# Clearing the inverse's PSUM banks on ScalarE and reordering the last score batches and the own-image products

### What is the reference?

```python
attn2 = softmax(q_landmarks @ k_landmarks.T)          # all 32 images, 12 heads
col, row = abs(attn2).sum(-1), abs(attn2).sum(-2)
z = attn2.T / (max(col) * max(row))                   # one scale for everything
for _ in range(6):
    xz = attn2 @ z
    z = 0.25 * z @ (13 * I - xz @ (15 * I - xz @ (7 * I - xz)))
h = h + attn1 @ (z @ (attn3 @ v)) @ w_proj.T + b_proj
# then: layernorm, attention, layernorm, 8 experts with top-2 weights
```

### What was edited?

ScalarE writes the zeros (copies from the zeroed `idle` tile) into the inverse's four banks: three after its copy T9 and one after Q4. TensorE's four clearing products go, and it waits for the semaphore `cleared` instead. On TensorE, M5 moves ahead of B14, the values V0 come between B14 and B15, the own transposes A0 go from before B15 to behind B16, V1 behind M6, and M6 ahead of the Gram products. On ScalarE, the copy A0 moves behind X15 and A1 behind X17. TensorE starts with 16 more no-operations (125 for 109).

```diff
-PE_LEAD = 109
+PE_LEAD = 125
...
         PE_ORDER = ("E0 E1 E2 T0 W4 E3 T1 Q0 T2 E4 T3 S0 Q1 E5 S1 T4 E6 S2 T5 M0 Q2 M1 E7 S3 T6 E8 S4 T7 M2 "
-                    "Q3 M3 E9 S5 T8 S6 T9 M4 Q4 C0 B14 C1 C2 A0 B15 B16 B17 A1 M5 V0 V1 G0 G1 M6 G2 M7 M8 G3").split()
+                    "Q3 M3 E9 S5 T8 S6 T9 M4 Q4 M5 B14 V0 B15 B16 A0 B17 A1 M6 V1 G0 G1 G2 M7 M8 G3").split()
...
-        ACT_ORDER = ("T0 T1 Q0 T2 T3 X0 X1 Q1 T4 X2 X3 T5 X4 X5 Q2 T6 X6 X7 T7 X8 X9 Q3 T8 X10 X11 T9 X12 X13 Q4 X14 A0 "
-                     "X15 A1 X16 X17 V0 G0 G1 G2 G3").split()
+        ACT_ORDER = ("T0 T1 Q0 T2 T3 X0 X1 Q1 T4 X2 X3 T5 X4 X5 Q2 T6 X6 X7 T7 X8 X9 Q3 T8 X10 X11 T9 Z0 Z1 Z2 X12 X13 Q4 Z3 X14 "
+                     "X15 A0 X16 X17 A1 V0 G0 G1 G2 G3").split()
...
-            def clear(b):
-                mm(b[:, 0:NP * S], idle[:, 0:128], idle[:, 0:NP * S], start=True, stop=True)
...
             def own_at(pair):
                 pe.wait_ge(an_done, 2)
+                if pair == 0:
+                    pe.wait_ge(cleared, OWN - 1)
...
-            clear_inverse(OWN - 1)
+            pe.wait_ge(cleared, OWN)
...
+            def clear(s):
+                if s < 2:
+                    act.wait_ge(h_done, TILES)
+                else:
+                    act.wait_ge(*((xt_sb, TILES) if s == 2 else (qk_sb, QK_PIECES * len(CHUNKS))))
+                copy(inv_bank[s][:, 0:NP * S], idle[:, 0:NP * S]).then_inc(cleared, 1)
```

More of the change, by code:

```diff
@@ L309, in build @@
         an_done, at_ps, at_sb, gram_ps, gram_sb = sem("an_done"), sem("at_ps"), sem("at_sb"), sem("gram_ps"), sem("gram_sb")
+        cleared = sem("cleared")
         v_ps, v_sb, u_ps, u_sb = sem("v_ps"), sem("v_sb"), sem("u_ps"), sem("u_sb")
@@ L581, in sums @@
                        start=(pair == 0), stop=(pair == PAIRS - 1)).then_inc(cs_ps, 1)
[L583 to L591, removed]
             def own_rows(s):
@@ L637, in _ @@
             run(PE_ORDER, {"W": lambda n: fill(cs_bank, n), "E": embed, "T": turn, "Q": qk, "S": scores, "M": sums, "A": own_at, "G": own_gram, "V": own_v,
-                           "C": clear_inverse, "B": batch_scores})
+                           "B": batch_scores})
             pe.wait_ge(sub_done, len(BATCHES))
@@ L907, in own_u @@
                          u_bank[s][rows, 0:NP * DH].rearrange("p (a n) -> p a n", n=DH)).then_inc(u_sb, 1)
-            run(ACT_ORDER, {"T": turned, "Q": qk, "X": exp, "A": own_at, "V": own_v, "G": own_g})
+            def clear(s):
[4 more added lines that the diff above has]
+                copy(inv_bank[s][:, 0:NP * S], idle[:, 0:NP * S]).then_inc(cleared, 1)
+            run(ACT_ORDER, {"Z": clear, "T": turned, "Q": qk, "X": exp, "A": own_at, "V": own_v, "G": own_g})
             def inverse(t, k):
```

### Where does the old version spend its time?

The page is one execution under the profiler, slowest core; times in us unless marked ns, Lnnn a source line. Parts: engine busy times, 40 slices in busy tenths (PEclk is TensorE's granted clock), DMA queues, the critical chain, the costliest instruction groups (busy, mean ns, idle before and its releaser), DMA issues.

```text
span 178.8 us, 6392 instructions; the slowest of 8 cores (177.0 to 178.8 us)
## 1 busy us (share of the span) xinstructions
PE 166.8 (93%) x2734; PEld 147.0 (82%) x2734; DVE 94.5 (53%) x331; ACT 74.1 (41%) x206; POOL 48.3 (27%) x97
## 2 busy tenths in 40 slices
PE   5499899999999998999999999999989999999992
PEld 3279889987978777669999978879788999999982
DVE  0014437693993995856666636885542643333321
ACT  2000167528245483534333444661474444333320
POOL 8024314142242242516666507101400000000000
PEclk9999999999999999999999999999999999999997
DMA  4999999999200000000000028993000000000000
GB/s 84 210 299 287 336 243 243 264 310 335 110 2 0 4 0 2 4 5 4 0 0 0 0 77 283 272 302 134 0 4 0 2 5 0 4 0 4 0 4 26
DMA packets 8028, 17.23 MB, mean 96 GB/s; under 512 B 1724, under 2 KB 4296, under 8 KB 8008
## 3 DMA queue, kind: packets, MB, share of 16 engines
q1 hardware_dynamic: 7892, 16.89, 32.4%
q10 hardware_dynamic: 116, 0.06, 0.1%
HBM read 16.83 MB, written 0.11 MB: 95 GB/s over the span
## 4 chain that ended last, share of the span: by engine, by line
PE 44%; DVE 4%; ACT 2%; issue 1%; POOL 1%; POOLq 0%; DVEq 0%
PE ps L659 11%; PE ps L828 11%; PE ps L812 10%; PE ps L677 2%; PE ps L489 1%; PE ps L792 1%; PE ps L733 1%; PE ps L732 1%; PE ps L689 1%; PE ps L690 1%; ACT L1002 1%; PE ps L765 1%; PE ps L493 1%; DVE stat_sb L1128 1%; DVE qm_sb L1165 1%
## 5 line engine op out<-in xcount | busy, mean ns | idle before, releaser
L998 ACT ACTIVATE ht_sb<-ps,b1t_sb 128x148 f32<-128x148 f32 x48 | 15.8, 381 | 20.2 <-PE ps L812 17.1
L1236 DVE TENSOR_TENSOR ht_sb<-ht_sb,cb_sb 128x148 f32<-128x148 f32 x48 | 13.4, 311 | 20.0 <-ACT ht_sb L998 19.6
L812 PE MATMUL ps<-xm_sb,w1t_sb 64*128 64x148 f32 x288 | 20.7, 292 | 0.5 <-ACT ht_sb L998 0.5
L812 PEld LDWEIGHTS ps<-xm_sb,w1t_sb 64*128 64x128 f32 x288 | 18.7, 187 | 2.0 <-issue 1.4
L828 PE MATMUL ps<-ht_sb,w2t_sb 128*64 128x148 f32 x288 | 19.9, 291 | 0.0
L828 PEld LDWEIGHTS ps<-ht_sb,w2t_sb 128*64 128x64 f32 x288 | 17.9, 137 | 0.9 <-issue 0.9
L1303 POOL TENSOR_TENSOR v_sb<-x_sb,cst_sb 128x228 f32<-128x228 f32 x24 | 14.3, 626 | 11.8 <-PE ps L659 11.8
L1267 POOL TENSOR_TENSOR ex_sb<-ex_sb,rz_sb 114x304 f32<-114x304 f32 (+1 forms) x18 | 11.5, 639 | 22.1 <-DVE rz_sb L1062 22.1
L521 PE MATMUL ps<-wtok_sb,pt_oth_sb 128*126 128x192 f32 x96 | 17.1, 328 | 0.0
L521 PEld LDWEIGHTS ps<-wtok_sb,pt_oth_sb 128*126 128x126 f32 x96 | 15.6, 188 | 1.0 <-issue 0.9
L566 PEld LDWEIGHTS ps<-kt_sb,qm_sb 128*114 128x114 f32 x128 | 14.0, 180 | 2.0 <-issue 1.5
(11 more groups left out here) (165 smaller groups left out, 269.5 us busy)
## 6 DMA issues: line engine op xcount, KB each, us to landing
w1t_sb<-w SPq DMA_DIRECT2D x8, 576.0 KB, 11.2
w2t_sb<-w SPq DMA_DIRECT2D x8, 576.0 KB, 7.0
pt_oth_sb<-pat_oth SPq DMA_DIRECT2D x8, 378.0 KB, 9.4
wqk_sb<-wqk SPq DMA_DIRECT2D x4, 192.0 KB, 8.2
wtok_sb<-w_tok SPq DMA_DIRECT2D x3, 192.0 KB, 3.9
pickt_sb<-pick SPq DMA_DIRECT2D x1, 512.0 KB
wv_sb<-wv SPq DMA_DIRECT2D x4, 72.0 KB
wproj_sb<-wproj SPq DMA_DIRECT2D x1, 288.0 KB
```

Source lines behind the costliest of these rows:

```text
L812: last = mm(h_bank[hidden_bank(j + i)][:, 0:MC], w1t[rows, e, f // 2, c, :], xm[rows, c, :], start=(c == 0), stop=(c == KC - 1))
L998: nc.scalar.activation(ht[:, j % RING, :], h_bank[hidden_bank(j)][:, 0:MC], ACT.Gelu, bias=b1t[:, e, f:f + 1])\
L1236: VE.tensor_tensor(ht[:, j % RING, :], ht[:, j % RING, :], cb[:, j // FC, :], ALU.mult).then_inc(hc_done, 1)
```

### What were the times without the change?

| | |
|---|---|
| median of 3 runs (lowest, highest) | 180.66 us (180.59, 181.5) |
| the profiled execution's own time | 180.62 us |
| its span on the slowest core (cores 177.0 to 178.8) | 178.8 us |
| granted clock of the cores | 0.99 to 1.00 |
| PE busy, DVE busy, ACT busy, POOL busy | 166.8, 94.5, 74.1, 48.3 us |
| PE matmuls | 2734 |
| ScalarE copy of 128x228 out of PSUM (L856, x_sb), mean | 361 ns |
| first patch product on PE, and idle just before it, for a transfer of patches | 3.98 us, 0.72 us |
| next such wait, and the product that ends it | 2.35 us, 7.89 us |
| first product of the inverse on PE | 79.87 us |

### Did it help?

Change in run time: +0.74%.

| | before | after |
|---|---|---|
| median of 42 runs each | 180.7 us | 182.44 us |
| ratio after to before | | 1.0074, 95% interval 1.0057 to 1.009 |
| profiled execution, its own time | 180.62 us | 182.13 us |
| its span, slowest core (all cores) | 178.8 us (177.0 to 178.8) | 180.3 us (177.0 to 180.3) |
| granted clock of the cores | 0.99 to 1.00 | 0.972 to 1.000 |

The kernel became slower: by 1.74 us, or 0.96%, by the medians of all 42 runs, and by 0.74% by the ratio. The page of the kernel after, of its slowest core (core 5): the span, TensorE's busy time, and the row of the granted clock in 40 slices of 4.5 us.

A forecast was written before the change was run, and what follows sets the result against it. From 65 us to the inverse a dependency chain, not TensorE's work, was taken as the bound. About 0.5 us from the earlier last maximum and perhaps 0.1 from the last clearing product summed to about -0.5: 180.1 us, range 179.3 to 180.9.

The forecast's parts named there:

- What starts the last maximum earlier starts the inverse earlier: Chain before the inverse: an earlier last maximum starts the inverse earlier, and the TensorE-bound rest moves with it; about -0.5 us.
- The start of the last scores: TensorE, batch 15: with the own transposes behind batch 16 it starts at about 67.17 instead of 67.97, 0.8 us earlier.
- The last batch's maximum: VectorE, before the inverse: the last maximum moves from 70.99 to about 70.45 us.
- The clears fit into ScalarE's gaps: ScalarE: three clears at about 0.36 us fall into gaps, the fourth is off the path; about 0.1 us overrun would delay copies.
- The 16 added no-operations: TensorE's start: they lie where TensorE waits for patches anyway, so no cost was counted.
- The forecast start of batch 17: TensorE: 67.17 plus 1.62 for batches 15 and 16 plus about 0.9 for the transposes, given as 69.65 instead of 70.16.
- The last clearing product: TensorE, between the own products and the inverse: its removal gives perhaps 0.1 us.
- The way to a slower kernel that was named: Third Gram product, ahead of the last two column sums, waits for ScalarE's copy; holding the last sum 1 us gives 181.6 us.
- the shorter chain arrives in full: Behind the last maximum VectorE works without a break, so all of the 0.5 us should arrive at 76.98.

### Why was the prediction wrong?

The prediction said 180.1 us, 0.5 faster, with 0.08 for a clear slowdown; measured were 182.44 us and a ratio of 1.0074 (1.0057 to 1.009), above the range of 179.3 to 180.9.

**Main cause.** The new order on TensorE leaves it without work for 1.00 us ahead of the last column sum, and TensorE's granted clock then falls to half (1.2 GHz instead of 2.4) from about 75 to 85 us on about half of the cores: 141 of 280 core records of the changed kernel had a mean clock under 0.985, against 1 of 200 and 1 of 104 of the kernel before on two chips. A core that is hit in full needs 4.15 us instead of 2.89 from the maximum to the first product of the inverse, and 25.8 us instead of 23.7 for the inverse: 3.4 us lost for 0.62 won, so 2.8 us in all. The metric is the slowest of eight cores, and in each of the 35 runs compared at least two of eight were hit; the kernel's time rises by less than 2.8 us, because the cores differed before already, by up to 1.8 us in the profile. Adding two filler products (1.13 us) in this wait kept the clock on 64 of 64 core records and turned 1.0074 into 0.9942 (0.9914 to 0.9971). With the new order alone, the clearing products still on TensorE, the clock fell on 28 of 32 and the ratio was 1.0211 (1.0174 to 1.0247). With the clears alone on ScalarE, where TensorE has no wait there, it fell on 1 of 80 and the ratio was 1.0006. The Trainium skill, page "TensorE: Matmul & The Clock Gate", Part 1, says that a hardware monitor passes fewer clock pulses to the array according to how busy TensorE has been recently. The traces agree in that the fall comes with the stretch of the wait: TensorE was busy for 2.85 us of the 4 (72 to 76 us) in which the clock fell, and the granted clock was 0.50 behind it. They do not show what decides for one core: two cores of the same execution were busy for 2.78 us of those 4 and kept 1.00.

**The step that failed.** "What starts the last maximum earlier starts the inverse earlier, and the TensorE-bound rest of the kernel moves with it." The first half is true on cores that keep their clock (2.87 to 2.88 us from the maximum to the inverse, for 2.89 before). The second took TensorE's speed as given. The prediction counted what each move did for the chain, and not what it took away from TensorE between the chain's links: the loss of 3.4 us on a hit core stood in its sum at nothing, without a reason. The column sum M5 and the values V0, about 1.4 us of work, had stood behind the last scores, in the stretch in which TensorE depends on VectorE's and GpSimd's last batches; put ahead of batch 15, they left that stretch with waits of 0.22 and 1.00 us, where the kernel before had none behind its last scores.

**The steps that held.**
- The start of the last scores: 1.76 us after batch 14's start instead of 2.68, so 0.9 us earlier for a forecast 0.8. The last batch's maximum comes 0.63 us earlier for a forecast 0.54, and VectorE passes all of it on (11.07 us from batch 14 to the maximum of the sums for 11.69).
- The clears fit into ScalarE's gaps. They took 0.91 us for three and 0.36 for the fourth, for a forecast 0.36 each, and ScalarE's idle time ahead of the last chunk's copies is 0.49 us before and after.
- The 16 added no-operations lie in a wait for patches: on the slowest core TensorE still waited 0.24 us for the first of them in the changed kernel, where it had waited 0.72. Nor do they cause the fall: with 109 instead of 125 the clock fell on 27 of 48 core records and the ratio was 1.0046 (1.0024 to 1.0068).

**Smaller misses.**
- The forecast start of batch 17 was added up as 67.17 + 1.62 + 0.9 = 69.65; the sum is 69.69, which gives the last maximum 0.50 us instead of 0.54.
- The last clearing product was given 0.1 us; from the maximum to the inverse it is 2.89 us before and 2.87 to 2.88 after on undisturbed cores.
- The way to a slower kernel that was named, a Gram product that holds up the last column sum, did not happen. That product did wait for ScalarE's copy, but for 0.22 us only, and the last column sum was not held up by it: TensorE was there 1.00 us too early.
- That the shorter chain arrives in full is not true of every core even at full clock. One core of the changed kernel waited 1.67 us in the first pass of the inverse's loop. With the clears alone on ScalarE, which shortens batch 14 to the maximum by 0.79 us, three cores (seven with 109 no-operations) waited 1.05 to 1.33 us there, and nothing was gained: ratios 1.0006 and 1.0024. The profile names no engine for this wait ("issue"). It was absent on all eight cores in the profile of the kernel with fillers. A late fetch of instructions is the likely cause. On the eleven cores with a wait of over 1 us (ten with the clears alone, one of the changed kernel) a transfer of 0.02 MB on the instruction queue ran 0.8 to 1.3 us behind the inverse's first product; on all eight cores of the kernel with fillers it ran 0.3 to 0.5 us ahead of it. The Trainium skill, page "Runtime: NRT & Kernel Launch", section "Instruction fetch mechanics", tells of instructions fetched by the engine's own DMA queue, block by block. The transfers agree with it, but no run varied the fetching by itself, so that the late transfer causes the wait is argued and not shown, and what makes it late is open.

### What carries over to other kernels?

Before moving work off TensorE or ahead in its order, look at what is left for it in the waits behind: a stretch that was full of work can get a wait, and the clock can be at half rate in what follows; here a wait of 1.0 us was followed, on about half of the cores, by a loss of up to 3.4. Check the granted clock of every core, since one profile's slowest core may or may not be hit, and try filler products of about the wait's length in it when no real work is left; here 1.13 us of them were enough. What a shorter chain in front of a TensorE-bound loop wins can be lost again in the loop's first pass, so look at that too.

### What did the runs show of the hardware that was not expected?

- The fall differs from core to core and from run to run with the same waits: in the changed kernel's profile five cores fell here and three did not, each with the wait of 0.99 to 1.01 us. From 72 to 76 us two that kept the clock were busy for 2.78 us, and four of those that fell for 2.85 to 3.01. The kernel before has a rarer one of its own in a late stretch: two of its cores took 76.3 us for the rest behind the inverse where the others took 75.2, with a 7 and an 8 in their clock rows.
- Moving 0.6 us of work into the wait, which leaves waits of 0.44 and 0.28 us, only made the fall rarer: 26 of 72 core records for 141 of 280, ratio 1.004.
- At half clock the 96 small products of one loop half (64x38) take 3.42 us instead of 1.95, a factor of 1.75 and not 2.
- Clearing a 128x228 stretch of a bank from a zeroed tile took ScalarE 0.36 us alone, and about 0.30 us each when three followed one another (0.91 us).
